# Moving the two row-spread matmuls of a redone scan step from behind a round to in front of its second and fourth group

## The chip, the cores and the metric

The kernel runs on one core of one Trainium2 chip. The metric is the device time of one launch in microseconds (us), as the median of several runs.

## What is computed

The input x has shape (4, 128, 128, 128) in float32. A token is one position of an image with its 128 channels; there are 65,536 of them. Cut to what matters:

```python
# layer 1, per token (the convolution block, run on the image and on its transpose, is pointwise,
# so both give the same; ln = layer norm over the channels)
t   = ln(ln_c(x));  t = t + (silu(ln(t)) @ W_out.T)
wht = ln(t) @ W_whiten.T
k   = square(relu(wht @ W_key.T))                 # 512 hidden
t   = t + sigmoid(wht @ W_recep.T) * (k @ W_value.T)
x   = x + 2 * t
# layer 2: a recurrence over the 16,384 tokens of each image
Wx  = batchnorm(ln_t(x_tokens) @ W.T)             # mean and variance over all tokens
def step(y, wx_t):
    y = sigmoid(wx_t + y @ V.T);  return y, y
x   = x_tokens + scan(step, 0, Wx)
```

## The kernel before

The work has two phases. **Phase 1** walks over 128 tiles of 512 tokens (layer 1, and the product `Wx` before batch norm) and stores two arrays to HBM, `x_prime` and `w_x`, each as 64 steps of 128x1024. It takes the first 1323 us and is untouched by the change.

**Phase 2, the scan.** The 16,384 steps of an image are cut into 256 chains that run side by side, each with 64 steps (`L`) after some warm-up rounds (`WARM` = 10; the kernel compares at the end whether they were enough). With 4 images there are 4 groups (`G`) of 256 columns (`CH`). A *round* is one step `s` of all four groups, and each group has PSUM bank `g`:

- A **plain** round: TensorE multiplies the old state by `V_T` (`v_y`, line 529), VectorE adds the scaled `Wx` in place (`argument`, line 781), ScalarE takes the sigmoid into SBUF (line 964), and that is the state for the next round.
- A **redone** round (`REDO`, the 17 even steps 18 to 50): its `Wx` isn't loaded from HBM. TensorE computes it anew from `x_prime` within the same accumulation (line 558, weights `wfs_T`, then line 559 with `V_T`), and ScalarE's sigmoid (line 975) reads the bank directly, with no VectorE work in between. Ahead of this, VectorE must scale `x_prime` by one factor for each token (`scaled`, line 796), and the factors must stand in all 128 partitions. Two matmuls per redone step do that, the *spreads* (`spread`, line 541): a 49x128 selector picks one row of a 49x512 array of factors and spreads it over the 128 partitions of one bank (`rse_parts[0]` is `y2_hi`'s storage, `rse_parts[1]` is `y2_lo`'s, so the trace names them y_hi and y_lo). They write banks 4 and 5 for even `i` and 6 and 7 for odd `i`.

The spreads for step `s + 4` are issued in round `s`, so rounds 14, 16, 18, ..., 46 carry one pair each: 17 pairs, 34 matmuls. Rounds 14 and 16 are plain, the other 15 are redone ones. VectorE's `scaled` for step `s + 2` stands behind the arguments of round `s`; it waits for `redo_mm`, which the spreads raise. From the third pair on, a spread first waits for `redo_ok`, which says that `scaled` has read its banks.

A float32 matmul shows as two passes in the trace, each with its own weight load (records of engine PEld). So a plain round has 8 passes of 256 columns and a redone one 16. The spreads are of type fp32r and have one pass each.

SyncE's queue stores each finished step to `out` and loads `x_prime` and, for steps that aren't redone, `w_x`, into a ring of 18 slots. GpSimd adds the state to `x_prime` (line 1099), two half steps of 512 columns per round, up to step 61.

The order of TensorE's work is the program's order, written out by hand:

Of the kernel before, what the change touches and what calls it, by code (L numbers as in the profile page):

```python
# [8 lines left out]
def metaformer_kernel(nc, x_c, x_t, ln0_rows_d, vecs_d, key_d, value_d, small_d, whiten_d, out, B):  # L9
# [3 lines left out]
    ALU, ACT, AX = mybir.AluOpType, mybir.ActivationFunctionType, mybir.AxisListType  # L13

    _, C, _ = x_c.shape
    COLS = x_c.shape[0] * x_c.shape[2]
    NT = COLS // N
    CH = COLS // (L * B)
    NC = B * CH
    TPS = NC // N  # L20
# [9 lines left out]
    REDO = list(range(SLOTS, L - TAIL, 2))  # L30
# [14 lines left out]
    with ctx:  # L45
        def sb(name, cols, dt=f32, rows=C):
            return ctx.enter_context(nc.sbuf_tensor(name, [rows, cols], dt))

        def sem(name):
            return ctx.enter_context(nc.semaphore(name))  # L50
# [5 lines left out]
        row_pick = sb("row_pick", len(REDO), f32r, rows=SQ + len(REDO))  # L56
# [28 lines left out]
        def wide(n):  # L85
# [49 lines left out]
        banks = [ctx.enter_context(nc.psum_tensor(f"bank{k}", [C, N], f32)) for k in range(8)]  # L135
        p_u, p_t1, p_ha, p_hb, p_hc, p_kv, p_xp, p_wx = banks

        rows_ready, weights_in, vecs_in, halves, pool_prep, dve_prep, pe_prep = (
            sem(n) for n in ("rows_ready", "weights_in", "vecs_in", "halves", "pool_prep", "dve_prep", "pe_prep"))
# [23 lines left out]
        rse_raw, rse_split, rse_cut, redo_mm, redo_ok = (sem(n) for n in ("rse_raw", "rse_split", "rse_cut", "redo_mm", "redo_ok"))  # L163
# [47 lines left out]
        def wait(eng, s, count):  # L211

            if not isinstance(count, int) or count > 0:
                eng.wait_ge(s, count)
# [29 lines left out]
        def slot(s):  # L244
            k = s % SLOTS
            return ahead[:, k * 2 * NC:(k + 1) * 2 * NC] if k < AHEAD else arena[:, (k - AHEAD) * 2 * NC:(k - AHEAD + 1) * 2 * NC]

        def wx_step(s):
            return tail[:, (s - L + TAIL) * NC:(s - L + TAIL + 1) * NC] if s >= L - TAIL else slot(s)[:, 0:NC]

        def xp_step(s):
            return slot(s)[:, NC:2 * NC]


        RP = SQ + len(REDO)
        wf, wfs_T = (value_T[:, k * C:(k + 1) * C] for k in range(2))
        rse_rows = [ln0_rows[0:RP, t * N:(t + 1) * N] for t in range(TPS)]
        rse_parts = [y2_hi[0:RP, :], y2_lo[0:RP, :]]

        def rse_spread(i, g):  # L260
            bank = banks[4 + 2 * (i % 2) + g * CH // N]
            return bank[:, g * CH % N:g * CH % N + CH]
# [9 lines left out]
        def group(ap, g):  # L272
            return ap[:, g * CH:(g + 1) * CH]
# [19 lines left out]
        def _(sp):  # L293
# [5 lines left out]
            def load_and_store(base, m):  # L299
                n0, _, _, _, n4, _, _, _, n8, _, n10 = (m - k for k in range(11))  # L300
                if live(base, n4):
                    wait(sp, xt_ok, base + n4 - 1)
                    sp.dma_start(x_ch[n4 % 2], x_c[bass.ds(base + n4, 1)].rearrange("t p c -> p (t c)")).then_inc(x_ch_in[n4 % 2], 16)
                if live(base, n0):
                    wait(sp, xn_ok, base + n0 - 1)
                    sp.dma_start(x_tok[n0 % 2], x_t[bass.ds(base + n0, 1)].rearrange("t p c -> p (t c)")).then_inc(x_tok_in[n0 % 2], 16)
                if live(base, n10):
                    wait(sp, wx_ok, base + n10 + 1)
                    sp.dma_start(half_step(wx_d, base, n10), wx[n10 % 2]).then_inc(wx_stored[n10 % 2], 16)
                if live(base, n4, PAIR_B - LATE):  # L310
                    wait(sp, turned, base + n4 + 1)
                    for g in range(BLK):
                        sp.dma_start(token_quarter(base + n4, g), rs_turn[SQ * g:SQ * g + 2 * BLK, :]).then_inc(rows_out[n4 % 2], 16)
                if live(base, n8):
                    wait(sp, xp_ok, base + n8 + 1)
                    sp.dma_start(half_step(xp_d, base, n8), xp[n8 % 2]).then_inc(xp_stored[n8 % 2], 16)
                if live(base, n4, PAIR_B - LATE):
                    wait(sp, rows_out[n4 % 2], ring(base, n4, 2, 16 * BLK))
                    sp.dma_start(rs_bc[n4 % 2], token_rows(base + n4)).then_inc(rows_in[n4 % 2], 16)
# [94 lines left out]
        def _(pe):  # L414
# [113 lines left out]
            def v_y(g, y):  # L528
                pe.matmul(banks[g][:, 0:CH], V_T, y, start=True, stop=True).then_inc(z_mm[g], 1)  # L529

            pe.wait_ge(bn_ok, NT)
            for w in range(1, WARM):
                for g in range(G):
                    pe.wait_ge(y_ok[g], w)
                    v_y(g, warm_y[g])
            def spread(i):

                if i > 1:
                    pe.wait_ge(redo_ok, G * (i - 1))
                for t in range(TPS):  # L540
                    mm = pe.matmul(banks[4 + 2 * (i % 2) + t][:, :], row_pick[:, i:i + 1].to_broadcast([RP, C]),  # L541
                                   rse_parts[t], start=True, stop=True)
                mm.then_inc(redo_mm, 1)

            for s in range(L):
                if s == 2:
                    pe.wait_ge(wf_scaled, 1)
                    pe.transpose(banks[7][:, 0:C], wf[:, :], ident[:, :]).then_inc(wf_turned, 1)
                if s == REDO[0]:
                    pe.wait_ge(wfs_ok, 1)  # L550
                for g in range(G):
                    pe.wait_ge(y_ok[g], WARM + s)
                    y = group(wx_step(s - 1), g) if s else first_y[g]
                    if s == KEEP + g:
                        pe.matmul(warm_kept[g], ident[:, :], warm_y[g], start=True, stop=True)
                    if s in REDO:
                        pe.wait_ge(redo_ok, G * REDO.index(s) + g + 1)
                        pe.matmul(banks[g][:, 0:CH], wfs_T[:, :], group(wx_step(s), g), start=True, stop=False)  # L558
                        pe.matmul(banks[g][:, 0:CH], V_T, y, start=False, stop=True).then_inc(z_mm[g], 1)  # L559
                    else:  # L560
                        v_y(g, y)
                if s + 4 in REDO:
                    if s + 4 == REDO[0]:
                        pe.wait_ge(pool_prep, 14)
                        pe.wait_ge(rse_split, TPS)
                    spread(REDO.index(s + 4))

            pe.wait_ge(redo_ok, G * len(REDO))
            for t in range(TPS):
# [27 lines left out]
        def _(dve):  # L597
# [38 lines left out]

            def step(base, m):
                n0, n1, n2, n3, n4, n5, n6, n7, _, n9, n10 = (m - k for k in range(11))
                if live(base, n4, PAIR_B - LATE):
                    wait(dve, rs_b_ok, base + n4 + 1)  # L640
# [148 lines left out]
            def scaled(i):  # L789

                s = REDO[i]
                dve.wait_ge(xp_in[s % SLOTS], 16 * (s // SLOTS + 1))
                wait(dve, added, TPS * (s - SLOTS + 1))
                dve.wait_ge(redo_mm, i + 1)
                for g in range(G):
                    dve.tensor_tensor(group(wx_step(s), g), group(xp_step(s), g), rse_spread(i, g), ALU.mult).then_inc(redo_ok, 1)

# [3 lines left out]
            for s in range(L):  # L801
                if s not in REDO:
                    if s < L - TAIL:
                        loads[s % SLOTS] += 16
                        dve.wait_ge(wx_in[s % SLOTS], loads[s % SLOTS])
                    elif s < L - WARM:
                        dve.wait_ge(wx_in[s % SLOTS], tail_due(s))
                    for g in range(G):
                        argument(g, wx_step(s), WARM + s)
                if s == 4:  # L810
                    dve.wait_ge(wf_turned, 3)
                    dve.tensor_copy(wfs_T[:, :], banks[7][:, 0:C]).then_inc(wfs_ok, 1)
                if s + 2 in REDO:
                    scaled(REDO.index(s + 2))
# [322 lines left out]
```

## Time and profile before

| | us |
|---|---|
| median of 3 runs | 1516.85 (1515.47 to 1518.12) |
| profiled execution, device time | 1517.26 |
| its span, first to last instruction | 1515.5 |
| phase 2, from the first round on | 1323.6 to the end |
| TensorE busy over the span | 98% |
| VectorE, ScalarE, GpSimd busy | 88%, 88%, 75% |
| mean granted TensorE clock | 0.987 of full speed |

All times in the trace are counted from the span's start. The profiled execution stands 0.4 us above the median. A timeline merges instructions of one kind that follow each other: "x2" has the start of the first and the time to the end of the last. A TensorE record is longer than its share of the engine, since its matmuls are pipelined: the step from one start to the next is what one costs.

### The profile page before, as it was taken

How to read it: one execution, taken by the hardware profiler on the slowest of the kernel's cores; microseconds unless marked ns; L12 is line 12 of the kernel's file. 1: busy time of each engine (PE TensorE's matmuls, PEld its weight loads, DVE VectorE, ACT ScalarE, POOL GpSimd, SP SyncE). 2: the span in 40 equal slices, each digit the busy share in tenths (PEclk: the TensorE clock that was granted, in tenths of full speed). 3: DMA queues.
4: the chain of work that ended last, by engine and by line, in shares of the span. 5: the costliest groups of instructions: out<-in, count | busy, mean ns of one | idle time of the engine just before them, and what ended most of it. 6: DMA issues, size and time to landing. Idle time of an engine off the chain costs nothing.

```text
span 1515.5 us, 33261 instructions
## 1 busy us (share of the span) xinstructions
PE 1478.8 (98%) x6561; PEld 1020.0 (67%) x6561; DVE 1339.7 (88%) x5709; ACT 1340.6 (88%) x2750; POOL 1134.0 (75%) x1070
## 2 busy tenths in 40 slices
PE   4999999999999999999999999999999999899998
PEld 3666666666666666666666666666666666477775
DVE  5899999999999999999999999999999997686457
ACT  4999999999999999999999999999999997586557
POOL 7777777777777777777777777777777775359888
PEclk6999999999999999999999999999999999999999
DMA  3354545555555554455544555666666654699999
GB/s 107 129 157 168 163 152 153 157 166 164 148 157 156 166 165 151 156 154 165 164 152 157 155 163 179 203 207 210 214 222 183 188 182 155 187 356 419 419 413 368
DMA packets 126949, 296.73 MB, mean 196 GB/s; under 512 B 21620, under 2 KB 21748, under 8 KB 126904
## 3 DMA queue, kind: packets, MB, share of 16 engines
q1 hardware_dynamic: 126184, 295.39, 59.0%
q10 hardware_dynamic: 720, 0.86, 0.2%
q14 instruction: 31, 0.25, 0.1%
q8 instruction: 14, 0.23, 0.1%
HBM read 194.98 MB, written 101.20 MB: 195 GB/s over the span
## 4 chain that ended last, share of the span: by engine, by line
PE 94%; DVE 2%; DMA 1%; POOL 1%; issue 1%; ACT 1%; ACTq 0%; SPq 0%; DVEq 0%; POOLq 0%
PE bank L439 29%; PE bank L418 11%; PE bank L423 10%; PE bank L425 10%; PE bank L424 10%; PE bank L430 7%; PE bank L494 7%; PE bank L529 6%; PE bank L558 2%; PE bank L559 2%; DVE bank L781 1%; PE bank L541 1%; DMA arena<-in_whiten 0%; ACT arena L903 0%; DMA arena<-rs_rows 0%
## 5 line engine op out<-in xcount | busy, mean ns | idle before, releaser
L439 PE MATMUL bank<-arena,value_T 128*128 128x512 f32 x1024 | 481.5, 592 | 0.4 <-DVE arena L735 0.4
L1062 POOL TENSOR_TENSOR arena<-arena,ln_rows 128x512 f32<-128x512 f32 x128 | 165.0, 1289 | 231.1 <-ACT arena L903 231.1
L600 DVE BATCH_NORM_STATS2 st<-arena 128x6 f32<-128x128 f32 x1536 | 317.1, 273 | 12.5 <-POOL arena L1065 5.9
L423 PE MATMUL bank<-y_hi,key_lo 128*128 128x512 f32 x512 | 323.7, 632 | 0.0
L439 PEld LDWEIGHTS bank<-arena,value_T 128*128 128x128 f32 x1024 | 183.9, 190 | 134.0 <-issue 122.6
L418 PE MATMUL bank<-ident,arena 128*128 128x128 f32 x1536 | 233.2, 275 | 10.3 <-ACT arena L910 7.7
L1023 POOL TENSOR_TENSOR rs_b<-veps_b,neg_half 128x8 f32<-128x8 f32 x130 | 214.2, 1648 | 10.2
L903 ACT ACTIVATE arena<-arena,shift,rs_a 128x128 f32<-128x128 f32 x512 | 209.9, 483 | 12.7 <-DVE shift L664 10.3
L418 PEld LDWEIGHTS bank<-ident,arena 128*128 128x128 f32 x1536 | 187.9, 142 | 47.8 <-ACT arena L910 14.7
L910 ACT ACTIVATE arena<-arena,shift,rs_a 128x128 f32<-128x128 f32 x512 | 210.1, 483 | 1.8 <-DVE shift L680 1.8
L1047 POOL TENSOR_TENSOR rs_a<-veps_a,neg_half 128x8 f32<-128x8 f32 x121 | 198.3, 1638 | 13.8 <-POOL veps_a L1043 6.6
L425 PE MATMUL bank<-y_hi,key_hi 128*128 128x512 f32 x512 | 201.8, 394 | 0.0
L424 PE MATMUL bank<-y_lo,key_hi 128*128 128x512 f32 x512 | 201.4, 393 | 0.0
L1065 POOL TENSOR_TENSOR arena<-arena,ln_rows 128x512 f32<-128x512 f32 x128 | 165.0, 1289 | 10.1
L1054 POOL TENSOR_TENSOR arena<-arena 128x512 f32<-128x512 f32 x128 | 164.1, 1282 | 9.5 <-PE bank L494 7.3
L600 DVE BATCH_NORM_STATS2 ste<-bank 128x6 f32<-128x128 f32 x512 | 114.1, 285 | 41.9 <-PE bank L418 38.5
L894 ACT ACTIVATE y_hi<-arena 128x512 fp32r<-128x512 f32 x128 | 80.9, 632 | 75.6 <-issue 52.8
L430 PEld LDWEIGHTS bank<-small_T,arena 128*128 128x128 f32 x1024 | 136.2, 194 | 14.9 <-ACT arena L931 4.3
L430 PE MATMUL bank<-small_T,arena 128*128 128x128 f32 x1024 | 138.0, 279 | 2.7 <-ACT arena L931 2.6
L424 PEld LDWEIGHTS bank<-y_lo,key_hi 128*128 128x128 f32 x512 | 98.0, 191 | 60.8 <-issue 60.3
L423 PEld LDWEIGHTS bank<-y_hi,key_lo 128*128 128x128 f32 x512 | 97.5, 191 | 60.9 <-issue 60.4
L494 PE MATMUL bank<-arena,wf_T 128*128 128x512 f32 x252 | 128.6, 592 | 0.0
(180 smaller groups left out, 3055.4 us busy)
## 6 DMA issues: line engine op xcount, KB each, us to landing
arena<-rs_rows SPq DMA_DIRECT2D x130, 512.0 KB, 4.9
arena<-in_x_t SPq DMA_DIRECT2D x128, 256.0 KB, 4.8
arena<-in_x_c SPq DMA_DIRECT2D x128, 256.0 KB, 5.2
x_prime<-arena SPq DMA_DIRECT2D x128, 256.0 KB, 2.0
w_x<-arena SPq DMA_DIRECT2D x128, 256.0 KB, 5.0
ahead<-x_prime SPq DMA_DIRECT2D x40, 512.0 KB, 6.4
out<-ahead SPq DMA_DIRECT2D x40, 512.0 KB, 7.3
arena<-x_prime SPq DMA_DIRECT2D x24, 512.0 KB, 8.1
```

The costliest lines, as they stand in the source:

```text
L418: mm = pe.transpose(bank[:, j * C:(j + 1) * C], tile[:, j * C:(j + 1) * C], ident[:, :])
L423: pe.matmul(bank, lo, m_hi, start=True, stop=False)
L424: pe.matmul(bank, hi, m_lo, start=False, stop=False)
L425: return pe.matmul(bank, hi, m_hi, start=False, stop=True)
L430: mm = pe.matmul(bank[:, j * C:(j + 1) * C], tile[:, j * C:(j + 1) * C], weights, start=True, stop=True)
L439: return pe.matmul(p_kv[:, :], value_T[:, j * C:(j + 1) * C], hid[j], start=(j == 0), stop=(j == HB - 1))
L494: pe.matmul(p_wx[:, :], wf_T[:, :], xp[n6 % 2], start=True, stop=True).then_inc(wx_mm, 1)
L600: s_ = dve.bn_stats(st[k][:, 6 * j:6 * j + 6], tile[:, j * C:(j + 1) * C])
L903: s_ = act.activation(xn[:, j * C:(j + 1) * C], x_tok[n0 % 2][:, j * C:(j + 1) * C], ACT.Identity, bias=shift0[:, j:j + 1], scale=rs_a[n0 ...
L910: s_ = act.activation(u[:, j * C:(j + 1) * C], t0[n1 % 2][:, j * C:(j + 1) * C], ACT.Identity, bias=shift1[:, j:j + 1], scale=rs_a[(n1 + P ...
L1023: pool.tensor_tensor(rs_b[:, 0:2 * BLK], veps_b[:, :], neg_half[:, :], ALU.pow).then_inc(rs_b_ok, 1)
L1047: pool.tensor_tensor(rs_a[n0 % 2][:, :], veps_a[:, :], neg_half[:, :], ALU.pow).then_inc(rs_a_ok, 1)
```

## The change

In round `s`, with `s + 4` a redone step, the first spread is issued in front of group 1 and the second in front of group 3, after the wait for that group's state, and no longer both behind group 3. Each spread now raises `redo_mm` by one (before: only the second did), and VectorE waits for two per redone step. Number, shapes, operands and banks of all instructions stay.

```diff
-            def spread(i):
-
-                if i > 1:
+            def spread(i, t):
+
+                if i > 1 and t == 0:
                     pe.wait_ge(redo_ok, G * (i - 1))
-                for t in range(TPS):
-                    mm = pe.matmul(banks[4 + 2 * (i % 2) + t][:, :], row_pick[:, i:i + 1].to_broadcast([RP, C]),
-                                   rse_parts[t], start=True, stop=True)
+                mm = pe.matmul(banks[4 + 2 * (i % 2) + t][:, :], row_pick[:, i:i + 1].to_broadcast([RP, C]),
+                               rse_parts[t], start=True, stop=True)
                 mm.then_inc(redo_mm, 1)
...
                 for g in range(G):
                     pe.wait_ge(y_ok[g], WARM + s)
+                    if g % 2 and s + 4 in REDO:
+                        if s + 4 == REDO[0]:
+                            pe.wait_ge(pool_prep, 14)
+                            pe.wait_ge(rse_split, TPS)
+                        spread(REDO.index(s + 4), g // 2)
                     y = group(wx_step(s - 1), g) if s else first_y[g]
...
-                if s + 4 in REDO:
-                    if s + 4 == REDO[0]:
-                        pe.wait_ge(pool_prep, 14)
-                        pe.wait_ge(rse_split, TPS)
-                    spread(REDO.index(s + 4))
...
-                dve.wait_ge(redo_mm, i + 1)
+                dve.wait_ge(redo_mm, TPS * (i + 1))
```

## Rows read from the trace of the kernel before

**Rows 1.** Page, span and part 1: busy us (share of the span) xinstructions.
```profile
span 1515.5 us, 33261 instructions
PE 1478.8 (98%) x6561; PEld 1020.0 (67%) x6561; DVE 1339.7 (88%) x5709; ACT 1340.6 (88%) x2750; POOL 1134.0 (75%) x1070
```

**Rows 2.** Chain that ended last, 1368 to 1396 us: start us, us, what.
```profile
1383.69 1.92 PE bank L529 x8
...
1389.20 0.65 PE bank L541 x2
```

**Rows 3.** Waits between 1377 and 1482 us: engine, line <- releaser, us, times, longest.
```profile
DVE bank L781 <- PE bank L529: 52.9, 17, 3.6
```

**Rows 4.** Stretches (us): busy by engine, PEclk, DMA share, GB/s.
```profile
1460.00:1470.00 10.00, 10.00 (x44) 7.50 (x42) 4.49 (x13) 6.13 (x14) 8.70 (x7) 1.00 1.03 408
```

**Rows 5.** Timeline of PE, round 20's end: start us, us, what [idle before].
```profile
1388.61 0.59 PE L559 MATMUL bank<-ahead,small_T 128*128 128x256 f32 x2
1389.13 0.50 PE L541 MATMUL bank<-y_hi,row_pick 49*128 49x512 f32 x1
1389.47 0.39 PE L541 MATMUL bank<-y_lo,row_pick 49*128 49x512 f32 x1
```

**Rows 6.** Timeline of PEld, the weight loads of the same stretch.
```profile
1389.13 0.18 PEld L541 LDWEIGHTS bank<-y_hi,row_pick 49*128 49x128 f32 x1 [0.33 <-issue]
1389.24 0.18 PEld L541 LDWEIGHTS bank<-y_lo,row_pick 49*128 49x128 f32 x1
1389.78 1.59 PEld L529 LDWEIGHTS bank<-ahead,small_T 128*128 128x128 f32 x8 [0.36 <-issue]
```

**Rows 7.** Timeline of PE, rounds 48 to 51, which carry no spread.
```profile
1474.93 0.59 PE L559 MATMUL bank<-arena,small_T 128*128 128x256 f32 x2
...
1475.36 1.89 PE L529 MATMUL bank<-arena,small_T 128*128 128x256 f32 x8
...
1480.67 1.89 PE L529 MATMUL bank<-arena,small_T 128*128 128x256 f32 x8
```

**Rows 8.** The spreads' matmuls: duration ns min/median/max, first and last start.
```profile
L541 PE MATMUL bank<-y_hi,row_pick x17: 491/497/501, 1372.0 to 1469.3; 49*128 49x512 f32 x17
L541 PE MATMUL bank<-y_lo,row_pick x17: 385/393/395, 1372.3 to 1469.6; 49*128 49x512 f32 x17
```

**Rows 9.** Timeline, rounds 19 and 20 of the scan.
```profile
1383.62 1.99 PE L529 MATMUL bank<-ahead,small_T 128*128 128x256 f32 x8
...
1384.43 1.72 DVE L781 SCALAR_TENSOR_TENSOR bank<-ahead,bn_scale,bank 128x256 f32<-128x256 f32 x4 [3.20 <-PE bank L529]
...
1385.48 0.30 PEld L558 LDWEIGHTS bank<-ahead,value_T 128*128 128x128 f32 x2 [0.26 <-ACT ahead L964]
...
1386.05 1.41 DVE L796 TENSOR_TENSOR ahead<-ahead,bank 128x256 f32<-128x256 f32 x4
```

**Rows 10.** Timeline of VectorE, rounds 15 to 17.
```profile
1373.45 3.57 DVE L781 SCALAR_TENSOR_TENSOR bank<-arena,bn_scale,bank 128x256 f32<-128x256 f32 x8 [0.87 <-PE bank L529]
1376.93 1.41 DVE L796 TENSOR_TENSOR ahead<-ahead,bank 128x256 f32<-128x256 f32 x4
1378.26 1.66 DVE L781 SCALAR_TENSOR_TENSOR bank<-arena,bn_scale,bank 128x256 f32<-128x256 f32 x4
1379.82 1.41 DVE L796 TENSOR_TENSOR ahead<-ahead,bank 128x256 f32<-128x256 f32 x4
```

**Rows 11.** Timeline of PEld, where rounds 16 and 18 begin.
```profile
1374.50 1.59 PEld L529 LDWEIGHTS bank<-arena,small_T 128*128 128x128 f32 x8 [0.26 <-ACT arena L964]
...
1379.32 0.30 PEld L558 LDWEIGHTS bank<-ahead,value_T 128*128 128x128 f32 x2 [0.63 <-issue]
```

**Rows 12.** Timeline of PE in phase 1, matmuls of 128 rows.
```profile
803.31 0.60 PE L418 MATMUL bank<-ident,arena 128*128 128x128 f32 x4
803.66 0.48 PE L423 MATMUL bank<-y_hi,key_lo 128*128 128x512 f32 x1
```

**Rows 13.** Timeline of GpSimd, where the redone rounds end.
```profile
1482.93 7.42 POOL L1099 TENSOR_TENSOR arena<-arena,tail 128x512 f32<-128x512 f32 x6 [0.17 <-ACT tail L964]
```

## The prediction

> **What bounds the kernel now.** I read the page first, for the share of each engine: TensorE is busy 98% of a span of 1515.5 us [rows 1], but that is a mean over two phases and only the scan holds the change. So next the chain that ended last, in the stretch of the redone rounds. It runs on TensorE alone: eight passes of a plain round, sixteen of a redone one, the two spreads, and round again [rows 2]. The spreads are links of that chain, 0.65 us in it. The waits of the same stretch say the same from the other side: VectorE's longest wait is 52.9 us for TensorE's line 529 [rows 3], and nothing in that view waits for a DMA. One warning stands in the stretches: the DMA engines are full (share 1.03, 408 GB/s) while TensorE is busy all of the time at full clock [rows 4]. I come back to it among the rivals.
>
> Then the timeline of one pair of rounds. From one plain round's start to the next it is 1389.78 - 1383.62 = 6.16 us with spreads [rows 6, 9], and 1480.67 - 1475.36 = 5.31 us where no spreads are issued [rows 7]. So a pair of spreads costs 0.85 us at present. In the redone round there is no hole that a spread could fill: a pass starts every 0.215 us (two from 1474.93 to 1475.36 [rows 7]), and the engine waits only once, at group 0, for the state of the plain round before it (0.26 us of idle weight loading, 1385.48 [rows 9]). Groups 1 to 3 find their state ready: the states come 0.43 us apart and each group of a redone round takes 0.86 us. The change puts nothing in front of group 0.
>
> **What the spreads cost where they are.** The 0.85 us splits up. While a round runs, the next weights are loaded under the running pass. Between line 559 and the first spread they aren't: the spread's load begins only at 1389.13, after 0.33 us without any load, and the first matmul of the pair is 497 ns long where the second is 393 [rows 5, 6, 8]. That 0.10 us is a load that nothing covers. The second spread starts 0.34 us after the first; without the uncovered load in it that is 0.24, call it 0.23 us [rows 5]. Then line 529's load again comes late, after 0.36 us without one [rows 6]. So, by subtraction:
>
> - the second spread, behind one of its own kind, adds 0.23 us;
> - a lone spread, with a way in and a way out, costs 0.85 - 0.23 = 0.62 us.
>
> What is different at these joints? At the end of a round without spreads there is no gap: line 559 at 1474.93 (x2), line 529 at 1475.36, 0.43 us for two passes [rows 7]. So it isn't the end of the round, nor the semaphore waits there. Nor is it the number type: in phase 1 four float32 transposes start at 803.31 (0.60 us in all with 275 ns for the last, so 0.11 apart) and the fp32r matmul behind them at 803.66 with 0.09 us of uncovered load in it [rows 12]; 0.35 + 0.09 is just four times 0.11, and nothing is lost at the change of type. What is left is the shape, 49 rows against 128.
>
> The Trainium skill has a rule for this: TensorEngine Tiling (Array Packing), section Tiling Modes, Key Properties, says that a change of the tiling mode drains the engine, and by its list 49 rows would fit a 64-row mode. By that rule each way in and out costs, wherever it stands, which speaks against this change; the sum would be the one below. The same skill says in TensorE: Matmul & The Clock Gate, on the load of weights, that a load is pulled ahead of running matmuls when row groups don't conflict; were that so at these joints, there would be nothing to lose by more of them, and the sum would be that of the first rival.
>
> **The change, part by part.**
>
> *The two spreads apart.* Each is now alone between passes of 128 rows: two ways in and two ways out where there was one of each. 2 x 0.62 - 0.85 = 0.39 us more per pair. TensorE is the chain in all of these rounds, so it is all paid. 15 pairs are in redone rounds; the 2 in the plain rounds 14 and 16 pay the same, since there the pair's time already exceeds the round's small slack. 17 x 0.39 = 6.6 us. The trace of before has no lone spread, so this is bounded. From below: only the way in costs again and the way out doesn't (0.18 us per pair): 3.1 us. From above: a lone spread's record must end before the next load begins: the load at 1389.13, 0.50 us to the end of its record, 0.10 us for the next load is 1389.73, against 1389.04 for a pass that follows at once (1388.61 + 2 x 0.215). That is 0.70 us each [rows 5, 8], 0.55 us per pair, 9.3 us. I take 0.39, as both parts are read off joints of the same two kinds.
>
> *Round 16, once.* In it VectorE has `scaled` for the first redone step behind the four arguments, and the arguments of round 17 behind that. Round 16 begins at T = 1374.50 [rows 11], and line 796 starts at 1376.93 and delays round 17's argument to 1378.26 = T + 3.76 [rows 10]. With two lone spreads inside the round, group 3's product comes 1.24 us later. Its argument starts at T + 0.10 (load) + 3 x 0.43 + 1.24 + 0.71 = T + 3.34, where 0.71 is the way from a first pass to VectorE (1384.43 - 1383.62 - 0.10 [rows 9]). `scaled` starts 0.39 later and holds VectorE 1.33 (1378.26 - 1376.93): round 17's first argument comes at T + 5.06, 1.30 us later than now. TensorE's round 18 waits for that state (0.63 us idle already now [rows 11]), so it moves by the same. 0.39 of it is counted above; 0.9 us is extra. Later rounds don't repeat this: a redone round has no arguments, and VectorE stands idle 3.20 us before the next ones [rows 9]. In round 14 there is no `scaled`; by the same sum round 15's first argument just about finds VectorE free (0.06 us).
>
> *The waits that move.* Spread `i` waits for the factors of two steps before to be used up; that `scaled` ran in the round before last (for round 20, which begins at 1385.48, it ran at 1379.82 [rows 9, 10]), and the redone matmuls of that very round need it too. It ends no later than now. VectorE's wait for two counts in place of one is met earlier: the last spread is issued before group 3 and no longer behind it, and its reader starts 2 us after the round (1386.05 against round 18's end at 1383.6 [rows 9]). Both cost nothing; should the cover go, each would be paid as a delay of the next redone round. The wait for the factors' split, moved forward by one round's length at step 14, is for work that GpSimd does ahead of its first add, long done by round 14. SyncE's and GpSimd's queues are not passed by anything.
>
> *What follows.* GpSimd does two adds per round and in the tail (from 1482.93 on) falls behind, but it enters the tail in step with ScalarE (0.17 us idle before it [rows 13]). So its part of the end moves by the whole delay, as does VectorE's.
>
> **Sum.** 6.6 + 0.9 = 7.5 us on the profiled execution: a span of 1515.5 + 7.5 = 1523.0, device time 1517.26 + 7.5 = 1524.8. That execution is 0.4 above the median; the median becomes 1516.85 + 7.5 = 1524.4 us, 0.5% slower.
>
> **The rivals.**
>
> 1. *More joints cost nothing more* (the change doesn't do what it costs by my sum): the pair's 0.85 us is an even charge on each spread, 0.42 us, alone or not. For it: no lone spread in the trace. Against: the second spread starts 0.34 us after the first with the load in it, and the idle loads stand on both outer sides only. The round 16 effect stays at about 1.0 us: 1517.8, within 0.2%. Chance 0.04.
> 2. *DMA is the real bound* and TensorE merely runs at its pace: 2.6 MB per pair of rounds at full DMA engines [rows 4]. Then a longer TensorE chain only eats the slack: 1516.9. Against it: VectorE, which reads the loaded data, waits for TensorE [rows 3], and 6.16 us is filled by TensorE's own passes. Chance 0.04.
> 3. *Faster*: the gaps belong to the border between a redone and a plain round, where a spread stands before the state-bound round, and not to the shape. Between groups in mid-round each spread then costs its bare stream, 0.21 us, and each pair gains 0.85 - 0.43 = 0.42: 17 x 0.42 = 7.1 us less, 0.5 back at round 16: 1510.2. It decides at a lone spread of 0.425 us. Against: the same border without spreads shows no gap [rows 7]. Chance 0.05.
> 4. *Half a penalty*: the lower bound, 3.1 + 0.8 = 3.9 us: 1520.7. Chance 0.08. The upper bound, 9.3 + 1.1 = 10.4: 1527.2. Chance 0.06.
>
> **How the numbers follow.** My forecast, each joint at its price, has 0.73. A change of 0.2%, 3.0 us, is about what a measurement of this kernel can tell from none. Slower by more than that: 0.73 + 0.08 + 0.06 = 0.87. Within: 0.08. Faster: 0.05. The range goes from the lower bound to the upper one, with 0.9 us and 0.6 us for the spread of the runs themselves: 1519.8 to 1527.8; the 0.13 for same and faster are left out, and some more at the edges.
>
> **What the changed profile would show.** Line 541: all 34 matmuls about 497 ns long, none at 393, and idle before its loads in 34 places and not 17. Line 529's first load after a redone round no longer late; in its place line 558's, in front of groups 1 and 3. A pair of rounds of 6.55 us in place of 6.16, one extra wait of TensorE before round 18, and DMA share below 1.03. Wrong would be the step on lone spreads if their matmuls stay below 0.62 us from pass to pass, and the whole account if the pair of rounds stays at 6.16 us or a load from HBM turns up as a releaser.

## The result and the profile after

The changed kernel is slower. Its median is 1524.38 us (1522.38 to 1524.70, 5 runs) against 1516.01 us for the kernel before in 5 runs; the ratio is 1.0051, with a 95% interval of 1.0040 to 1.0061, or 6 to 9 us. The forecast was 7.5 us more, and 1524.4 us as the median. The profiled execution took 1524.7 us with a span of 1522.9, so 7.4 us more than the one before on both counts.

First the pair of rounds, the answer to [rows 5, 6]. The timeline of TensorE in the changed kernel, rounds 19 to 21 (lines 558 and 559 are now 562 and 563, line 541 is 540):

```profile
1385.80 1.89 PE L529 MATMUL bank<-ahead,small_T 128*128 128x256 f32 x8
...
1388.09 0.59 PE L563 MATMUL bank<-ahead,small_T 128*128 128x256 f32 x2
1388.61 0.50 PE L540 MATMUL bank<-y_hi,row_pick 49*128 49x512 f32 x1
1389.04 0.70 PE L562 MATMUL bank<-ahead,value_T 128*128 128x256 f32 x2
...
1390.44 0.59 PE L563 MATMUL bank<-ahead,small_T 128*128 128x256 f32 x2
1390.96 0.50 PE L540 MATMUL bank<-y_lo,row_pick 49*128 49x512 f32 x1
1391.39 0.70 PE L562 MATMUL bank<-ahead,value_T 128*128 128x256 f32 x2
...
1392.36 1.89 PE L529 MATMUL bank<-ahead,small_T 128*128 128x256 f32 x8
```

Line 529 starts at 1385.80 and again at 1392.36: 6.56 us for the pair, where it was 6.16. Each spread now stands in a place of its own. Without it line 562 would start 0.43 us after line 563, at 1388.52; it starts at 1389.04, 0.52 us later, and its record holds 0.10 us of uncovered load: 0.62 us for a lone spread. At the round's end the gap is gone, 1392.36 follows 1391.93 with no spread between them.

The view of line 540 (durations in ns, min/median/max), against [rows 8]:

```profile
L540 PE MATMUL bank<-y_hi,row_pick x17: 490/497/497, 1370.7 to 1473.8; 49*128 49x512 f32 x17
...
L540 PE MATMUL bank<-y_lo,row_pick x17: 490/497/498, 1372.2 to 1476.2; 49*128 49x512 f32 x17
...
  issue: 10.6, 32
  ACT arena L963: 0.7, 2
```

All 34 spreads are now as long as the first of a pair was, and TensorE's weight loads are late before all 34 (32 + 2), where they were late before 17.

Rounds 16 to 18, VectorE's timeline, against [rows 10]:

```profile
1378.21 0.49 DVE L780 SCALAR_TENSOR_TENSOR bank<-arena,bn_scale,bank 128x256 f32<-128x256 f32 x1 [0.57 <-PE bank L529]
1378.61 1.40 DVE L795 TENSOR_TENSOR ahead<-ahead,bank 128x256 f32<-128x256 f32 x4
1379.93 1.66 DVE L780 SCALAR_TENSOR_TENSOR bank<-arena,bn_scale,bank 128x256 f32<-128x256 f32 x4
```

and the weight loads where rounds 16 and 18 begin, against [rows 11]:

```profile
1374.93 0.30 PEld L529 LDWEIGHTS bank<-arena,small_T 128*128 128x128 f32 x2 [0.20 <-ACT arena L963]
...
1380.99 0.30 PEld L562 LDWEIGHTS bank<-ahead,value_T 128*128 128x128 f32 x2 [1.43 <-issue]
```

With T = 1374.93, the start of round 16, its last argument comes at T + 3.28 (forecast T + 3.34), `scaled` right behind it, and round 17's first argument at T + 5.00 (forecast T + 5.06, before T + 3.76). Round 18 begins 6.06 us after round 16; it was 4.82.

The waits from 1377 to 1490 us, against [rows 3], name no load from HBM. What grew is ScalarE's wait for the products of the redone rounds, line 563. First the line of the kernel before, then the changed one:

```profile
ACT ahead L975 <- PE bank L559: 11.7, 30, 0.4
```

```profile
DVE bank L780 <- PE bank L529: 59.9, 19, 3.6
ACT ahead L974 <- PE bank L563: 24.1, 30, 1.0
...
PEld bank L540 <- issue: 10.3, 31, 0.3
...
PEld bank L562 <- DVE ahead L795: 2.2, 9, 0.2
```

One releaser is new, VectorE's `scaled` (line 795) in front of line 562, never for more than 0.2 us. It stands at the load behind the first spread of a pair. That load is late by 0.24 us, the one behind the second spread by 0.25 with no engine named, and `scaled` for that step had ended 6 us before (1381.50 + 1.41 against 1389.04). So it is the same late load and no wait for VectorE.

**The tally.** A clean measure inside one execution is the stretch from round 14's first weight load to VectorE's first argument of the tail (round 51). Before, it runs from 1370.06 to 1481.38: 111.32 us. After, it is 1370.11 to 1488.90: 118.79 us, 7.47 more. Of it 1.62 us fall before round 18 begins (10.88 for 9.26 us) and 5.85 behind, which is 15 x 0.39. Everything behind it takes as long as before, 34.0 us to the end of the span (1522.9 - 1488.90) where it was 34.1, GpSimd entering the tail in step again, as in [rows 13]:

```profile
1490.46 7.41 POOL L1098 TENSOR_TENSOR arena<-arena,tail 128x512 f32<-128x512 f32 x6 [0.17 <-ACT tail L963]
```

Last the DMA engines. The stretch 1490 to 1500 us of the kernel before and of the changed one (columns as in [rows 4]):

```profile
1490.00:1500.00 10.00, 10.00 (x46) 6.61 (x46) 9.99 (x24) 9.90 (x24) 10.00 (x9) 1.00 1.03 418
```

```profile
1460.00:1470.00 10.00, 10.00 (x40) 6.85 (x38) 4.67 (x13) 5.64 (x14) 8.01 (x8) 1.00 1.03 418
...
1490.00:1500.00 10.00, 10.00 (x45) 7.14 (x45) 9.64 (x23) 9.56 (x23) 9.83 (x9) 1.00 0.80 324
```

In the redone rounds they stay as full as before; only in the tail do they run out of work. The last load of `x_prime` is issued at about the same time in the kernel before and in the changed one, although TensorE is 7 us behind in the latter:

```profile
1486.31 0.33 SPq L328 DMA_DIRECT2D ahead<-x_prime  x1
```

```profile
1485.59 0.33 SPq L328 DMA_DIRECT2D ahead<-x_prime  x1
```

So in these rounds the queue goes at its own pace, and TensorE doesn't set it. How far away that pace is as a floor, the experiments ask too.

### The profile page after: what moved, and what is told of

Same layout as the page of the kernel before. It is cut to its first block, busy times and chain, and to the rows that moved or that the text cites. A ratio compares the mean times of both kernels' runs of the same rounds, so it can differ in the third digit from the quotient of the medians.

```text
span 1522.9 us, 33247 instructions
## 1 busy us (share of the span) xinstructions
PE 1487.3 (98%) x6561; PEld 1020.6 (67%) x6561; DVE 1338.3 (88%) x5709; ACT 1341.1 (88%) x2750; POOL 1134.2 (74%) x1070
## 4 chain that ended last, share of the span: by engine, by line
PE 94%; DVE 3%; DMA 1%; POOL 1%; issue 1%; ACT 1%; SPq 0%; ACTq 0%; DVEq 0%; POOLq 0%
PE bank L439 28%; PE bank L418 11%; PE bank L423 10%; PE bank L425 10%; PE bank L424 10%; PE bank L430 7%; PE bank L494 7%; PE bank L529 6%; PE bank L562 2%; PE bank L563 2%; DVE bank L780 1%; PE bank L540 1%; DMA arena<-in_whiten 0%; DMA rs_rows<-rs_turn 0%; ACT arena L902 0%
```

## The experiments

Theory: the loss is a way in and a way out of 0.2 us each, wherever matmuls of few rows stand between matmuls of 128 rows, and the change doubles their number. Rivals: the number type (float32 next to fp32r), the place in mid-round, an even charge per spread; and DMA as the hidden bound. In this section "the stretch" is that of the tally. It leaves out what comes earlier, which strays by up to 3 us between executions: round 14 begins between 1367.91 and 1370.91 us in the traces of this document.

### 128 rows in place of 49, both spreads behind the round

```diff
-        row_pick = sb("row_pick", len(REDO), f32r, rows=SQ + len(REDO))
+        row_pick = sb("row_pick", len(REDO), f32r, rows=128)
...
+        spread_parts = [y2_hi[0:128, :], y2_lo[0:128, :]]
...
-                    mm = pe.matmul(banks[4 + 2 * (i % 2) + t][:, :], row_pick[:, i:i + 1].to_broadcast([RP, C]),
-                                   rse_parts[t], start=True, stop=True)
+                    mm = pe.matmul(banks[4 + 2 * (i % 2) + t][:, :], row_pick[:, i:i + 1].to_broadcast([128, C]),
+                                   spread_parts[t], start=True, stop=True)
...
```

Only the selector's added rows are zero; those of the factors' array hold what phase 1 left there.

> The kernel before, with the spreads as matmuls of 128 rows in place of 49 (the selector's rows 49 to 127 are zero), both still behind the round. Shape theory: the late weight loads vanish (no idle before line 541's first load nor before line 529's behind it), all spread matmuls last about 393 ns, a pair costs 2 x 0.21 to 0.23 us in place of 0.85, so a pair of rounds takes 5.74 to 5.77 us, and round 16 is held by VectorE anyway: 16 x 0.4 = 6.4 us faster than before, about 1509.6 us. Number-type theory (the loss comes from float32 next to fp32r): nothing changes, 6.16 us per pair of rounds. Even-charge theory (0.42 us for each spread as such): nothing changes either.

Weight loads and matmuls of this kernel at the end of round 20 (line 542 is the spread, 530 the plain round, 560 the old 559), each a timeline of one engine:

```profile
1387.10 0.19 PEld L542 LDWEIGHTS bank<-y_hi,row_pick 128*128 128x128 f32 x1
1387.31 0.19 PEld L542 LDWEIGHTS bank<-y_lo,row_pick 128*128 128x128 f32 x1
1387.54 1.72 PEld L530 LDWEIGHTS bank<-ahead,small_T 128*128 128x128 f32 x8
```

```profile
1386.88 0.59 PE L560 MATMUL bank<-ahead,small_T 128*128 128x256 f32 x2
1387.12 0.58 PE L542 MATMUL bank<-y_hi,row_pick 128*128 128x512 f32 x1
1387.54 0.40 PE L542 MATMUL bank<-y_lo,row_pick 128*128 128x512 f32 x1
1387.77 1.89 PE L530 MATMUL bank<-ahead,small_T 128*128 128x256 f32 x8
```

No load is late any more, although the types still change. The records overlap (the first spread's counts from its issue, while the last pass of line 560 still runs, so it reads 0.58), but from 1386.88 to 1387.77 there are two passes of 0.215 and 0.46 us for both spreads. The pair of rounds is 5.77 us, the stretch 1369.11 to 1474.06 = 104.95 us, 6.4 less than before, as expected. The number of rows is what counts; the number type and the even charge are out.

And the time? 1516.16 us, ratio 0.9995 (0.9986 to 1.0004): no gain at all. TensorE, VectorE and GpSimd finish their work some 7 us earlier, and the end stays. The wait of SyncE's queue for the last stores (who <- whom: us, times, longest), in the kernel before and in this one, and this kernel's last stretches (columns as in [rows 4]) say why:

```profile
SPq L394 <- DMA out<-ahead: 1.7, 1, 1.7
```

```profile
SPq L395 <- DMA out<-ahead: 7.5, 1, 7.5
```

```profile
1500.00:1505.00 5.00, 1.49 (x4) 0.27 (x2) 3.59 (x9) 1.03 (x3) 2.67 (x3) 0.99 1.03 421
1505.00:1510.00 5.00, 0.00 (x0) 0.00 (x0) 0.00 (x0) 0.00 (x0) 0.00 (x0) 0.50 0.98 400
```

All engines are idle from 1505 us on while the DMA engines write out at 400 GB/s, and SyncE waits 7.5 us for the last stores where it waited 1.7. From the end of the stretch to the end of the span it is 40.2 us, where the kernel before and the changed one take 34: the difference is time that only the DMA engines need. The last load of `x_prime` goes out at 1485.48 us, again at about the same time.

### 128 rows, spreads apart as in the changed kernel

The same edit made in the changed kernel.

> The changed kernel (spreads in front of groups 1 and 3) with 128 rows. Shape theory: being apart costs nothing in each pair now, the pair of rounds is the same 5.74 to 5.77 us as with 128 rows behind the round; only round 16's effect is left, about 0.5 us (round 17's first argument at T + 4.3 in place of T + 3.76): about 1510.1 us, 14 us faster than the changed kernel. Theory that the place in mid-round is what costs: 0.39 us per pair stays, 6.6 us above its partner with the spreads behind the round.

The stretch is 1369.96 to 1475.35 = 105.39 us, 0.44 above its partner, and the pair of rounds 5.77 us again. So being apart in mid-round costs nothing by itself, and what is left is round 16's effect, forecast at 0.5. The time is 1516.61 us, ratio 0.9996 (0.9987 to 1.0005), which can't be told from its partner's; but both end with the DMA engines, so here the stretch tells and the time doesn't. The expected times of both kernels were over 6 us too low, for the reason above.

### Both spreads of 49 rows together, in front of group 1

```diff
+                    if g == 1 and s + 4 in REDO:
...
+                        spread(REDO.index(s + 4))
```

> The kernel before, with both spreads of 49 rows together in front of group 1 (one way in, one way out, in mid-round). Joint theory: the pair of rounds stays 6.16 us and only round 16's effect comes, about 0.9 us: 1516.9 us. Theory that the place in mid-round is what costs: 6.55 us per pair of rounds, 7 us slower than before. Theory that a pair in mid-round is hidden: 7 us faster.

TensorE's timeline of round 20:

```profile
1384.99 0.59 PE L564 MATMUL bank<-ahead,small_T 128*128 128x256 f32 x2
1385.52 0.50 PE L541 MATMUL bank<-y_hi,row_pick 49*128 49x512 f32 x1
1385.86 0.40 PE L541 MATMUL bank<-y_lo,row_pick 49*128 49x512 f32 x1
1386.19 0.70 PE L563 MATMUL bank<-ahead,value_T 128*128 128x256 f32 x2
```

One way in, one way out, 6.17 us per pair of rounds, the stretch 112.11 us. That is 0.79 more than before, and it is round 16's effect, expected at about 0.9: the idle time before round 18 is 1.43 us, as in the changed kernel. The time, 1516.74 us, ratio 1.0001 (0.9992 to 1.0010), can't show so little. Within a pair of rounds the place costs nothing and hides nothing; parting the pair costs.

### 72 and 64 rows

> The kernel before, with spreads of 72 rows, behind the round. If what counts is that the array is divided at up to 64 rows (tiling mode), 72 rows are like 128: 5.74 to 5.77 us per pair of rounds, about 1509.6 us. If any difference of the row count from 128 makes the way in and out, it stays like before: 6.16 us and 1516 us.

> The kernel before with spreads of 64 rows. 49 rows lost time at both ends of the pair, 72 and 128 rows did not. If the border is the array's half (64), this is like 49 rows: late loads, a pair of rounds of 6.16 us. If it lies below 64: 5.77 us.

The view of the spreads' line, 72 rows:

```profile
L542 PE MATMUL bank<-y_hi,row_pick x17: 578/587/588, 1371.6 to 1463.1; 72*128 72x512 f32 x17
```

and 64 rows:

```profile
L542 PEld LDWEIGHTS bank<-y_hi,row_pick x17: 182/182/183, 1369.6 to 1466.9; 64*128 64x128 f32 x17
L542 PE MATMUL bank<-y_hi,row_pick x17: 491/497/500, 1369.6 to 1466.9; 64*128 64x512 f32 x17
```

64 rows are 49 over again: the stretch is 111.26 us (before 111.32), the pair of rounds 6.16, every load late by 0.33 us. 72 rows are like 128: 105.10 us, 5.77 us. The border lies between 64 and 72 rows. The Trainium skill has a border there too (TensorEngine Tiling (Array Packing), section Tiling Modes: no row tiling with 128 rows, two row tiles of 64, and four of 32). Its rule that a change of mode drains the engine fits all seven kernels of 49, 64, 72 and 128 rows so far. These runs show the late loads and their price, not the drain itself, and none has 32 rows or fewer.

The time at 72 rows is 1516.49 us (ratio 0.9998, 0.9989 to 1.0007), again held by the DMA engines. The 64-row kernel ran once, 1514.79 us; single runs of the kernel before went from 1514.76 to 1518.64 beside it.

### The change in two parts

```diff
-                    if g % 2 and s + 4 in REDO:
+                    if g % 2 and s + 4 in REDO and s + 4 <= REDO[1]:
```

with the other pairs behind the round; and the reverse, with `> REDO[1]`.

> The changed kernel with the spreads apart for the first two redone steps only (rounds 14 and 16), the other 15 pairs behind the round as before. By my sum: 2 x 0.39 and 0.85 for round 16, together 1.6 us slower than before (about 1518), the pair of rounds from round 18 on 6.16 us. If round 16 has nothing special: 0.8 us.

> The other part alone: behind the round for the first two redone steps, apart for the 15 pairs in redone rounds. By my sum 15 x 0.39 = 5.9 us slower than before (about 1522.3), round 18 begins as in the kernel before, pairs of rounds 6.55 us. The rival that the start-up of rounds 14 to 17 carries most of the loss: under 3 us.

First two only: stretch 1368.26 to 1481.19 = 112.93 us, +1.61; the time 1518.19 us, ratio 1.0008 (0.9999 to 1.0018), which alone would not tell 1.6 us from none. Last 15 only: 1367.91 to 1485.06 = 117.15 us, +5.83; 1523.40 us (4 runs), ratio 1.0048 (1.0031 to 1.0064). Together 7.44, the whole 7.47. The weight load where round 18 begins, in the first kernel and in the second:

```profile
1379.14 0.30 PEld L562 LDWEIGHTS bank<-ahead,value_T 128*128 128x128 f32 x2 [1.44 <-issue]
```

```profile
1377.16 0.30 PEld L562 LDWEIGHTS bank<-ahead,value_T 128*128 128x128 f32 x2 [0.64 <-issue]
```

1.44 us against 0.64 us of idle: the 0.8 us that round 16 adds on top of its two joints sits where it was placed.

### Fewer bytes

```diff
             def load_xp(s):
-                sp.dma_start(xp_step(s), columns(xp_d, s)).then_inc(xp_in[s % SLOTS], 16)
+                n = N if s in range(36, 44) else NC
+                sp.dma_start(xp_step(s)[:, 0:n], columns(xp_d, s)[:, 0:n]).then_inc(xp_in[s % SLOTS], 16)
```

These kernels leave out half of the columns of `x_prime` in eight steps, so their output isn't whole and only their times count.

> The kernel before, but the loads of x_prime for steps 36 to 43 bring only half of the columns (8 x 256 KB = 2.1 MB less, 5.0 us of DMA time at 419 GB/s); the output of these steps is therefore not the reference's. If TensorE's chain sets the end of the kernel before, this changes nothing (within 1.5 us of before); if the DMA queue does, it is up to 5 us faster.

> The same saving of 2.1 MB in the kernel with 128-row spreads behind the round, whose TensorE work ends 7.4 us earlier than before but whose time did not fall; the output of steps 36 to 43 is not the reference's. Theory that the DMA engines, full from 1370 us on, are the floor there: about 5 us faster than before, 1511. Theory that something else holds the end (GpSimd's adds, the final checks): no change, 1516.

With 49 rows: 1516.40 us, ratio 0.9999 (0.9990 to 1.0009). With 128 rows: 1512.03 us, ratio 0.9966 (0.9954 to 0.9979). Against its partner's 0.9995 that is 4.4 us less, by the two intervals together an estimated 2 to 7; the profiled spans differ by 2.7 (1514.3 and 1511.6). The DMA share of 1490 to 1500 us, in the 49-row kernel and in the 128-row kernel:

```profile
1490.00:1500.00 10.00, 10.00 (x47) 6.62 (x45) 9.99 (x24) 9.90 (x24) 10.00 (x9) 1.00 0.69 276
```

```profile
1490.00:1500.00 10.00, 10.00 (x40) 6.21 (x40) 9.99 (x24) 8.81 (x21) 10.00 (x9) 1.00 1.03 417
```

So the kernel before is held by the chain through TensorE and, in the tail, VectorE and GpSimd, and taking bytes away does nothing for it; the kernel with 128 rows is held by the DMA engines. The two floors lie close together: against the kernel before, the 128-row kernel on its DMA floor is 0.8 us faster, by its interval between 0.6 slower and 2.1 faster. And the DMA queue goes its own way in both: with 49 rows and fewer bytes the last load of `x_prime` goes out at 1480.63 us, 5.7 earlier than in the kernel before, while the stretch stays (1369.26 to 1480.56 = 111.30 us).

Rows of the kernel before could have hinted at it. A pair of rounds moves five arrays of 128x1024 float32 (two loads of `x_prime`, one of `w_x`, two stores), 2.62 MB. At the 418 GB/s of the redone rounds that is an estimated 6.3 us, and TensorE's pair of rounds took 6.16.

### Trading TensorE's gain for bytes

```diff
-    REDO = list(range(SLOTS, L - TAIL, 2))
+    EVEN = list(range(SLOTS, L - TAIL, 2))
+    EXTRA = [27, 39]
+    REDO = sorted(EVEN + EXTRA)
+    ROW = {s: k for k, s in enumerate(EVEN + EXTRA)}
```

> 128-row spreads behind the round, and two more steps (27 and 39) redone, so that their w_x is not loaded: 1.0 MB or 2.5 us of DMA time less. Each costs TensorE about 1.6 us (a redone round for a plain one) and 0.43 us (two spreads): 4.1 us of the 7.4 that the 128 rows gave. Theory that DMA is the floor of the 128-row kernel: its span of 1514.3 falls by 2.5 to about 1511.8 us, the time by some 2.5 to 4 us against before (1513). Theory that the end isn't held by the DMA engines: no gain.

> 128-row spreads, the second of each pair behind the next round (a plain one, where its 0.21 us partly lies in TensorE's wait for the state of group 0), and three more redone steps (25, 33, 41). DMA: 3.75 us less than the 128-row kernel, so 1510.6 us of span if TensorE keeps up; TensorE: 6.1 us more for the steps and up to 17 x 0.14 = 2.4 less for the place. About 1511.5 to 1513 us. If the place in the plain round gains nothing, TensorE and GpSimd hold the end at about 1514.

Two more: 1514.14 us, ratio 0.9987 (0.9978 to 0.9996), the only kernel here with whole output whose interval lies below the kernel before: 2.0 us faster (0.6 to 3.3). Its span is 1511.1 us. Its stretch is 108.84 us, 3.9 above the 128-row kernel's (4.1 expected). Its DMA engines begin to run out of work at the end, and from the end of the stretch to the end of the span it is 34.0 us again, so the chain of the engines holds it and not the DMA:

```profile
1490.00:1500.00 10.00, 10.00 (x46) 6.82 (x46) 10.00 (x23) 9.91 (x23) 10.00 (x9) 1.00 0.99 403
1500.00:1505.00 5.00, 4.29 (x10) 1.54 (x9) 5.00 (x13) 2.88 (x8) 5.00 (x5) 1.00 0.75 300
```

Three more, with the second spread behind the plain round: 1515.51 us, ratio 0.9995 (0.9986 to 1.0004), where 1511.5 to 1513 was expected: a miss. The place did about what was expected, 5.64 us per pair of rounds in place of 5.77. The spread of an extra step comes late for VectorE, a wait that was not foreseen, in the waits from 1377 to 1480 us (line 802 is `scaled`):

```profile
DVE ahead L802 <- PE bank L547: 9.1, 2, 4.6
...
DVE arena L802 <- PE bank L547: 4.6, 1, 4.6
```

But these waits delayed nothing: in their timeline TensorE's weight loads stand idle before round 18 (1.0 us, at 1379.64) and not again until 1476.06. Its stretch is 109.41 us, 0.6 longer than with two; the expected terms give 108.7 (104.95 + 6.1 - 2.4). What came dearer are the steps. Round 21 begins at 1388.84, round 23 at 1394.94 and round 27 at 1407.94 us, with the extra step 25 and its spreads in between: 6.10 and 13.00 us, together 2.18 more than three pairs of 5.64. Three steps cost 6.5 us and not 6.1, and the place gave 16 x 0.13 = 2.1 and not 2.4, which makes up the stretch. The medians with two and with three steps differ by 1.4 us; what lies ahead of the stretch, where round 14 began at 1368.29 and at 1370.91 us, isn't explained.

## Why the prediction was right, and what it did not see

- *TensorE's chain sets the pace of the redone rounds.* Right for a delay: each 0.39 us per pair of rounds came through to the end, and the way from round 51 to the end stayed at 34 us. One reading on the way was wrong: the 52.9 us of [rows 3] aren't VectorE's longest wait but the sum of 17, the longest 3.6 us.
- *A lone spread costs 0.62 us.* Right: 0.62 us, read off the changed kernel at both places; 0.39 us per pair, 15 times over.
- *The joint comes from the shape.* It was found by leaving out the end of the round and the number type on rows of the kernel before; 128 and 72 rows showed it. The bounds of 0.18 and 0.55 us per pair weren't needed.
- *Round 16.* Forecast 0.9 us on top of the joints, measured 0.85 (6.06 - 4.82 - 0.39), and 0.8 by the difference of the two waits.
- *What the changed profile would show.* Line 541's 34 long matmuls, the late loads of line 558, the longer wait of round 18: all there. One sign was wrong: the DMA share was to fall below 1.03 in general. From 1460 to 1470 us it is still 1.03; the slack showed only from 1490 on, at 0.80. The queue kept its own pace until the loads ran out at 1486 us, and a share of 1.03 says that there is work ahead, not how much is spare.
- *Rival 2, DMA as the bound.* As forecast, it hid nothing of an added delay. But the argument against it, that VectorE waits for TensorE, shows only that TensorE's chain is the longer one, not by how much. The DMA floor was about 1 us away, at most 2.
- *Rival 3, faster.* Its price, 1510.2 us, was wrong as a time, however the joints had behaved: a TensorE chain that is 6.4 us shorter was built, and it ended at 1516.16. The step that fails there is that so much less on TensorE's chain is so much less at the end.

The closeness of 1524.4 to 1524.38 is in part luck: the medians of the same kernel before ranged from 1516.01 to 1517.12 in these comparisons. The difference of the two profiled executions, 7.4 against 7.5, and that of the stretch, 7.47, are the better test.

## What to carry to other kernels

Matmuls of at most 64 rows (49 and 64 were tried) among matmuls of 128 are dear at the seam and not in themselves: keep them together, or pad them with zero rows beyond 64 so that no seam arises; here the padding took 6.4 us off a stretch of 111 without moving anything. Before counting such a gain, look at what ends second: a delay on the chain that ends last is paid in full, as it was here, but a saving only down to the next floor, and a DMA share of 1.0 in a stretch where no engine waits for a DMA is the sign of a floor that may be close. Bytes over rate, set against the time of the round, says how close. And when a step is moved within a round, work out by itself the one place where another engine's queue holds several steps, round 16 here.

## What the runs showed of the hardware

- With 49 or 64 rows the weight load next to 128-row matmuls came 0.33 us after the last, about 0.2 us of lost stream on the way in and 0.2 on the way out. With 72 or 128 rows there was none, at the same change between float32 and fp32r.
- With 128 rows two spreads of 512 columns cost 0.46 us of TensorE in all, with 49 rows 0.85 together and 1.24 apart.
- Reads and writes together ran at 408 to 421 GB/s from 1370 to 1500 us in the kernel before, and 2.1 MB less gave 4.4 us (an estimated 2 to 7) where this was the floor, 5.0 by the rate.
